# The attention stage written out as 71 steps without a loop on the engines, with constant waits and addresses

## Chip, cores and metric

One NeuronCore of a Trainium2 chip runs the whole program. The time is device microseconds (us) of one execution; the kernel before takes 2272.37 us (median of three runs, 2271.86 to 2276.11). Engines: PE (TensorE matmul), PEld (its weight loads, issued by the same sequencer), DVE (VectorE), ACT (ScalarE), POOL (GpSimd), SP (SyncE, which issues most DMAs).

## What is computed

One layer of a vision transformer on 64 images: patches of 16 x 16 pixels become 196 tokens plus a class token, then attention, then a mixture of experts.

```python
h = _L0_tok_ref(x, W, b, class_token, gamma, beta)   # patches @ W.T + b, class token, positions, layer norm
h = h + _L0_attn_ref(_layernorm(h), w_qkv, w_proj)   # 12 heads of 16, rotary, causal softmax
h = h + _L0_ffn_ref(_layernorm(h), Wsc, ...)         # two sets of 4 experts, routed, with a capacity
```

## The kernel before

The program has three stages on one core: `attention` (embedding, attention and the router's logits of all 64 images), `route` (ranks and lists of tokens per expert) and `experts` (twice, once for each set of experts). The change is in `attention` alone, and in the helpers at lines 81 to 169 that it calls.

`attention` is a software pipeline written by hand. One image is 200 rows (197 tokens, padded), as two tiles of 100. In step s each engine does its part for images s, s-1, ... s-7, each in another stage of its life: `step` (PE, L671 to 705; ACT, DVE, POOL and SP have their own) lists in a fixed order which stage of which image comes, such as `n1_turn(i(2))` (transpose the normalised rows of image s-2), `scores(i(4), 1)`, `qk(i(2), 0)`. There are 64 images and the last stage lags 7 steps, so there are 71 steps. Engines meet through semaphores that only count up; a wait in step s needs a value that is a linear function of the image's number. Buffers rotate over 8, 4, 3 or 2 copies.

`run_steps` (L145) emits the 71 steps of an engine. Steps 0 to 6 and 63 to 70 are written out with constants. Steps 7 to 62 are a loop on the engine of 7 iterations with 8 steps each: within it the image's number is a register expression, so a wait goes through `reg_wait` and an address through `bass.ds`.

```python
def run_steps(eng, body):
    for s in range(LOOP_FROM):
        body(Step(s, s))
    with eng.Fori(0, (LOOP_TO - LOOP_FROM) // UNROLL) as it:
        for c in range(UNROLL):
            body(Step(it * UNROLL + (LOOP_FROM + c), LOOP_FROM + c))
    for s in range(LOOP_TO, IMAGES + LAST):
        body(Step(s, s))
```

`reg_wait` (L126) waits for a register's value; on SP, and where `alone` is asked for, it adds a wait for the semaphore `started`. `alone` is set in `stats` on DVE (L891; the wait between `bn_stats` and `bn_aggr`) and in `causal` on POOL (L1067). In steps 7 to 62 a chunk of the experts' weights is also loaded (SP), split in two parts (ACT L815, POOL L1083) and stored (SP), one of 56 chunks in each step.

Lines that matter below: L499 `turn`, four transposes by PE, of the rows `n` at the start of a step and of `att` later in it; L174 to 176 `split3`, three matmuls for one product; L922 `n1_lo` (DVE), for which PE's `qk` waits; L902 and L903 in `stats` (DVE), two instructions on 100 x 2 elements; L971 `normalise` (DVE); L987 `residual` (DVE), once per image, in the step that is 6 after the image's own; L1064 `rope_sum` (POOL).

Of the kernel before, what the change touches and what calls it, by code (L numbers as in the profile page):

```python
# [30 lines left out]
IMAGES = 64  # L31
# [3 lines left out]
T = 100  # L35
ROWS = 2 * T
C = 192
KIN = 3 * PIX * PIX // 128
HEADS = 12
D = C // HEADS  # L40
# [40 lines left out]
UNROLL = 8  # L81
LOOP_FROM = 7
LOOP_TO = 63
# [3 lines left out]
assert LOOP_TO - LOOP_FROM == ALL_E * QE and LAST <= LOOP_FROM  # L87
# [6 lines left out]
VW = 32  # L94
# [3 lines left out]
class At:  # L98


    def __init__(self, n, u):
        self.n, self.u = n, u % UNROLL
        self.static = isinstance(n, int)

    def times(self, k, add):

        return self.n * k + add if self.static or k != 1 else self.n + add


class Step:  # L110
    def __init__(self, n, c):
        self.n, self.c = n, c
        self.static = isinstance(n, int)

    def image(self, lag):

        if self.static:
            j = self.n - lag
            return At(j, j) if 0 <= j < IMAGES else None
        return At(self.n - lag, self.c - lag)  # L120
# [41 lines left out]
def use_count(at, use, uses):  # L162

    lag, slot = divmod(uses[use], SLOTS)
    if at.static:
        return 0, uses_until(at.n + lag, slot, uses)
    mid = IMAGES // 2
    k = len(uses)
    return k, uses_until(mid + lag, slot, uses) - k * mid
# [38 lines left out]
def attention(nc, sb, sem, psum, x, w_emb, tok_rows, pos, gamma, beta, w_qk, w_v, w_proj, w_router, b_router,  # L208
# [3 lines left out]
    with ExitStack() as own:  # L212
# [29 lines left out]
        h_new = [buf(f"h_new{i}", [T, 2, C]) for i in range(UNROLL)]  # L242
# [10 lines left out]
        v_aug = [buf(f"v_aug{i}", [T, 2, HEADS * (D + 1) + VW - D - 1]) for i in range(UNROLL)]  # L253
# [74 lines left out]
        def bank_free(pe, at, use):  # L328

            s, uses = shared[use]  # L330
            k, add = use_count(at, use, uses)
            wait(pe, s, at, k, add - 1)

        def bank_over(eng, at, use):

            s, uses = shared[use]
            k, add = use_count(at, use, uses)
            wait(eng, s, at, k, add)

        def wait_dma(eng, sems, at, per, back=0):  # L340

            n = len(sems)
            if at.static:
                j = at.n - back
                if j >= 0:
                    eng.wait_ge(sems[j % n], per * (j // n + 1))
                return
            u = (at.u - back) % n
            assert per % n == 0 and UNROLL % n == 0
            reg_wait(eng, sems[u], (at.n - back) * (per // n) + (per - per // n * u))  # L350

        with nc.Block() as block:

            @block.sync
            def _(sp):
                def load_x(at):
                    if at is None:
                        return
                    wait(sp, xlo_done, at, 1, -1)
                    sp.dma_start(x_in[at.u % 2][:], x[bass.ds(at.n, 1)].rearrange("b p k t -> (b p) k t"))\  # L360
                        .then_inc(x_loaded[at.u % 2], 16)

                sp.dma_start(raw_emb, w_emb).then_inc(wemb_loaded, 16)
                load_x(At(0, 0))
# [48 lines left out]
                def load_stacks(at):  # L413

                    if at is None:
                        return
                    if at.static and at.n == 0:
# [12 lines left out]
                def store_rows(at):  # L430
                    if at is None:
                        return
                    wait(sp, n2_done, at, 1, 1)
                    rows = expert_in.rearrange("(b t p) c -> b p t c", b=IMAGES, t=2)
                    sp.dma_start(rows[bass.ds(at.n, 1), :, :, 0:C].rearrange("b p t c -> (b p) t c"), n2[at.u % 2][:])\
                        .then_inc(rows_stored[at.u % 2], 16)
                    rows = out.rearrange("(b t p) c -> b p t c", b=IMAGES, t=2)
                    sp.dma_start(rows[bass.ds(at.n, 1)].rearrange("b p t c -> (b p) t c"), h1[at.u % 2][:])\
                        .then_inc(rows_stored[at.u % 2], 16)

                def load_chunk(s):
                    if s.static:
                        return
                    c, p = s.n - LOOP_FROM, (s.c - LOOP_FROM) % 2
                    reg_wait(sp, chunk_lo, c + 1)
                    if s.c < LOOP_FROM + 2:
                        sp.wait_ge(chunk_out[p], 16)
                    sp.dma_start(w_raw[p][:], w_experts[bass.ds(c, 1)].rearrange("q p n -> (q p) n"))\
                        .then_inc(chunk_in[p], 16)

                def store_chunk(s):
                    if s.static:
                        return
                    c, p = s.n - LOOP_FROM, (s.c - LOOP_FROM) % 2
                    reg_wait(sp, chunk_lo, c + 3)
                    sp.dma_start(w_parts[bass.ds(c, 1)].rearrange("q p n -> (q p) n"),
                                 w_part[p][:].bitcast(F32).rearrange("p a n -> p (a n)")).then_inc(chunk_out[p], 16)
# [10 lines left out]
                run_steps(sp, step)  # L468
# [6 lines left out]
            def _(pe):  # L475
                def first_image(at, sem, count):

                    if at.static and at.n == 0:
                        pe.wait_ge(sem, count)
# [226 lines left out]
                run_steps(pe, step)  # L706
# [3 lines left out]
            def _(act):  # L710
# [47 lines left out]
                def values(at):  # L758
                    if at is None:
                        return  # L760
                    wait(act, v_done, at, 1, 1)
                    if at.static and at.n == 0:
                        act.wait_ge(ms, UNROLL)
# [45 lines left out]
                def chunk_hi_part(s):  # L809
                    if s.static:  # L810
                        return
                    c, p = s.n - LOOP_FROM, (s.c - LOOP_FROM) % 2
                    reg_wait(act, chunk_in[p], (c - p) * 8 + 16)
                    reg_wait(act, chunk_out[p], (c - p) * 8 + 16)
                    act.copy(w_part[p][:, 0, :], w_raw[p][:]).then_inc(chunk_hi, 1)  # L815
# [35 lines left out]
                run_steps(act, step)  # L851
# [3 lines left out]
            def _(dve):  # L855
# [36 lines left out]
                def stats(at, n, src):  # L892
# [4 lines left out]
                    wait(dve, bn[n], at, 1, 1, alone=True)  # L897
# [94 lines left out]
                def add_router_bias(at):  # L992
# [3 lines left out]
                    dve.tensor_tensor(logits[:, bass.ds(at.n * 2, 2), :],  # L996
# [23 lines left out]
                run_steps(dve, step)  # L1020
# [3 lines left out]
            def _(pool):  # L1024
                pool.memset(q_st[0][0:1].bitcast(F32), -1.0).then_inc(minus_set, 1)
                pool.memset(half[:], -0.5).then_inc(minus_set, 1)
                for i in range(UNROLL):
                    pool.memset(v_aug[i][:], 1.0).then_inc(ms, 1)
# [38 lines left out]
                def causal(at, unit):  # L1067
# [3 lines left out]
                    wait(pool, exp_done, at, UNITS, unit + 1, alone=True)  # L1071
# [6 lines left out]
                def chunk_lo_part(s):  # L1078
                    if s.static:
                        return  # L1080
                    c, p = s.n - LOOP_FROM, (s.c - LOOP_FROM) % 2
                    reg_wait(pool, chunk_hi, c + 1)
# [16 lines left out]
                run_steps(pool, step)  # L1099
# [736 lines left out]
```

## Time and profile before

| | |
|---|---|
| median of three runs | 2272.37 us |
| profiled execution, its own time | 2282.77 us |
| its span | 2281.0 us |
| PE busy | 1827.6 us (80%) |
| PE weight loads busy | 1634.3 us (72%) |
| DVE busy | 1549.4 us (68%) |
| POOL busy | 1416.5 us (62%) |
| ACT busy | 982.3 us (43%) |
| instructions traced | 61177 |

The page's 40 slices of 57 us show where the stages lie: PE is at 8 or 9 tenths from the third slice on (attention), at 1 and 0 for four slices after the middle (route), then at 8 or 9 again for most of the rest (experts).

```profile
PE   2799999899899898998999810019988889897996
DVE  3578878788788787887887368706555555564665
PEclk9799999999999999999999555559999999898998
```

A digit is a tenth of the slice; PEclk is the granted TensorE clock in tenths, where 10 tenths are 2.4 GHz and 5 are 1.2 GHz. Shares over the whole span say little about one stage; the stage is read by the windows further down.

### The profile page before, as it was taken

How to read it: one execution, taken by the hardware profiler on the slowest of the kernel's cores; microseconds unless marked ns; L12 is line 12 of the kernel's file. 1: busy time of each engine (PE TensorE's matmuls, PEld its weight loads, DVE VectorE, ACT ScalarE, POOL GpSimd, SP SyncE). 2: the span in 40 equal slices, each digit the busy share in tenths (PEclk: the TensorE clock that was granted, in tenths of full speed). 3: DMA queues.
4: the chain of work that ended last, by engine and by line, in shares of the span. 5: the costliest groups of instructions: out<-in, count | busy, mean ns of one | idle time of the engine just before them, and what ended most of it. 6: DMA issues, size and time to landing. Idle time of an engine off the chain costs nothing. (4 is left out here: it accounts for less than half of the span.)

```text
span 2281.0 us, 61177 instructions
## 1 busy us (share of the span) xinstructions
PE 1827.6 (80%) x18297; PEld 1634.3 (72%) x18297; DVE 1549.4 (68%) x3641; ACT 982.3 (43%) x1927; POOL 1416.5 (62%) x1727
## 2 busy tenths in 40 slices
PE   2799999899899898998999810019988889897996
PEld 2688878788788787887887610019877888896996
DVE  3578878788788787887887368706555555564665
ACT  2356656566566565665665400003323232232332
POOL 3456666666666666666665217756777777674564
PEclk9799999999999999999999555559999999898998
DMA  2445556556555565565564112032222552522642
GB/s 80 122 133 173 165 156 171 154 166 170 149 169 166 150 176 152 163 175 149 169 175 114 44 18 2 2 85 49 40 38 39 122 124 36 122 33 54 165 67 65
DMA packets 192583, 256.90 MB, mean 113 GB/s; under 512 B 72179, under 2 KB 151674, under 8 KB 192328
## 3 DMA queue, kind: packets, MB, share of 16 engines
q1 hardware_dynamic: 143048, 194.76, 31.5%
q0 software_dynamic: 34048, 24.54, 7.4%
q10 hardware_dynamic: 15232, 34.45, 5.4%
q8 instruction: 130, 2.13, 0.4%
q14 instruction: 125, 1.02, 0.1%
HBM read 314.85 MB, written 96.15 MB: 180 GB/s over the span
## 5 line engine op out<-in xcount | busy, mean ns | idle before, releaser
L958 DVE TENSOR_REDUCE s_row_max<-psum 100x4 f32<-100x800 f32 (+2 forms) x320 | 283.3, 901 | 60.3 <-PE psum L567 55.3
L794 ACT ACTIVATE s_p_k<-psum 100x800 f32<-100x800 f32 (+2 forms) x320 | 240.4, 775 | 136.8 <-PE psum L595 136.7
L1617 PE MATMUL psum<-s_e_w,s_e_act_hi 128*128 128x384 f32 x864 | 280.3, 389 | 22.0 <-DVE s_e_act_lo L1717 20.9
L1074 POOL TENSOR_SCALAR_AFFINE_SELECT s_p_k<-s_p_k 100x400 f32<-100x400 f32 (+2 forms) x320 | 193.1, 613 | 165.8 <-ACT s_p_k L794 165.5
L1677 ACT ACTIVATE s_e_act<-psum,s_e_b 128x256 f32<-128x256 f32 x444 | 182.8, 472 | 238.5 <-PE psum L176 215.7
L1039 POOL TENSOR_TENSOR s_rstd<-s_var_eps,s_minus_half 100x2 f32<-100x2 f32 x192 | 133.0, 693 | 209.1 <-DVE s_var_eps L903 209.1
L1538 POOL DMA_INDIRECT out_rows<-s_e_y,s_e_idx_out x140 | 226.0, 1614 | 52.6 <-issue 41.4
L174 PE MATMUL psum<-s_e_xt_hi,s_e_w 96*128 96x256 f32 x888 | 252.6, 284 | 0.0
L176 PE MATMUL psum<-s_e_xt_hi,s_e_w 96*128 96x256 f32 x888 | 249.6, 281 | 0.0
L175 PE MATMUL psum<-s_e_xt_lo,s_e_w 96*128 96x256 f32 x888 | 249.6, 281 | 0.0
L1666 ACT CAST s_e_xt_hi<-psum 96x512 fp32r<-96x512 f32 x76 | 44.2, 582 | 461.9 <-issue 255.4
L1525 POOL DMA_INDIRECT s_e_rows<-expert_in,s_e_idx_in x156 | 167.3, 1072 | 119.2 <-DVE s_e_scale L1697 56.2
L174 PE MATMUL psum<-s_wemb_hi,s_x_hi 128*100 128x192 f32 x768 | 205.9, 268 | 36.0 <-DVE s_x_lo L860 32.9
L1619 PE MATMUL psum<-s_e_w,s_e_act_lo 128*128 128x192 f32 x864 | 225.4, 261 | 0.0
L174 PE MATMUL psum<-s_w_hi,s_n1t_hi 128*100 128x384 f32 (+1 forms) x512 | 166.1, 324 | 68.8 <-DVE s_n1t_lo L922 68.8
L176 PE MATMUL psum<-s_wemb_hi,s_x_lo 128*100 128x192 f32 x768 | 200.5, 261 | 0.0
L175 PE MATMUL psum<-s_wemb_lo,s_x_hi 128*100 128x192 f32 x768 | 200.3, 261 | 0.0
L1617 PEld LDWEIGHTS psum<-s_e_w,s_e_act_hi 128*128 128x128 f32 x864 | 174.6, 202 | 35.8 <-DVE s_e_act_lo L1717 30.8
L1619 PEld LDWEIGHTS psum<-s_e_w,s_e_act_lo 128*128 128x128 f32 x864 | 177.4, 205 | 0.0
L1703 DVE TENSOR_TENSOR s_e_xt_lo<-psum,s_e_xt_hi 96x512 fp32r<-96x512 f32 x76 | 52.2, 687 | 176.5 <-ACT s_e_xt_hi L1666 176.2
L174 PEld LDWEIGHTS psum<-s_e_xt_hi,s_e_w 96*128 96x128 f32 x888 | 169.0, 190 | 0.1
L176 PEld LDWEIGHTS psum<-s_e_xt_hi,s_e_w 96*128 96x128 f32 x888 | 168.9, 190 | 0.0
(202 smaller groups left out, 5511.3 us busy)
## 6 DMA issues: line engine op xcount, KB each, us to landing
s_e_w<-w_parts ACTq DMA_DIRECT2D x152, 1152.0 KB
s_x_in<-in_x SPq DMA_DIRECT2D x64, 600.0 KB, 5.3
s_q_stack<-qk_dram SPq DMA_DIRECT2D x384, 75.0 KB, 2.6
s_k_stack<-qk_dram SPq DMA_DIRECT2D x384, 75.0 KB, 2.7
w_parts<-s_w_part SPq DMA_DIRECT2D x56, 384.0 KB
qk_dram<-s_qkt_hi SPq DMA_DIRECT2D x64, 300.0 KB, 2.7
qk_dram<-s_qkt_lo SPq DMA_DIRECT2D x64, 300.0 KB, 3.2
s_w_raw<-in_w_experts SPq DMA_DIRECT2D x56, 192.0 KB, 5.2
```

The costliest lines, as they stand in the source:

```text
L174: eng.matmul(out, a_hi, b_hi, start=first, stop=False)
L175: eng.matmul(out, a_hi, b_lo, start=False, stop=False)
L176: return eng.matmul(out, a_lo, b_hi, start=False, stop=last)
L794: ins = act.activation(dst.rearrange("p (s a) q -> p a s q", a=2), t_banks[:, :, at0:at0 + (b - a) * n].rearrange("p a (s q) -> p a s q", ...
L958: ins = dve.tensor_reduce(rmax[at.u % 2][:, t, 0:HEADS].rearrange("p (a s) -> p a s", a=2)[:, :, a:b], s_banks[:, :, at0:at0 + (b - a) * n ...
L1039: pool.tensor_tensor(rstd[n][:], var_eps[n][:], half[:], ALU.pow).then_inc(root_done[n], 1)
L1074: ins = pool.affine_select(out=d, in_=d, compare_op=ALU.is_ge, fill=0.0, base=0, pattern=[[0, 2 * (b - a)], [1, T]], channel_multiplier=-1)
L1525: pool.indirect_dma_start(rows[tile.p][:, n, :], None, expert_in, bass.IndirectOffsetOnAxis(ap=idx_in[tile.p][:, n:n + 1], axis=0), bounds ...
L1538: pool.indirect_dma_start(out, bass.IndirectOffsetOnAxis(ap=idx_out[tile.p][:, n:n + 1], axis=0), y[tile.p][:, n, :], None, bounds_check=N ...
L1617: pe.matmul(l2_bank[p][n], act_p[0][p][:, f, s], w2b[p][:, q, :, at:at + C], start=(f == 0), stop=False, skip_group_check=True)
L1619: mm = pe.matmul(l2_bank[p][n][:, 0, :], act_p[1][p][:, f, s], w2b[p][:, q, 0, at:at + C], start=False, stop=(f == FT - 1), skip_group_che ...
L1677: ins = act.activation(act_f[tile.p][:, f, :], l1_bank[k][:, i, :], ACT.Gelu, bias=b1b[tile.p][:, f:f + 1])
```

## The change

`At` and `Step` lose their register form, `run_steps` calls each step with a number, and every wait and address in `attention` is a constant. Order of the stages in a step, buffers, counts and the steps with a chunk (7 to 62) stay. `route` and `experts` keep their text.

```diff
-UNROLL = 8
-LOOP_FROM = 7
-LOOP_TO = 63
+BUFFERS = 8
+CHUNK_FROM = 7
...
 class Step:
-    def __init__(self, n, c):
-        self.n, self.c = n, c
-        self.static = isinstance(n, int)
+    def __init__(self, n):
+        self.n = n
 
     def image(self, lag):
 
-        if self.static:
-            j = self.n - lag
-            return At(j, j) if 0 <= j < IMAGES else None
-        return At(self.n - lag, self.c - lag)
+        j = self.n - lag
+        return At(j) if 0 <= j < IMAGES else None
+
+    def chunk(self):
+
+        c = self.n - CHUNK_FROM
+        return c if 0 <= c < ALL_E * QE else None
...
-def wait(eng, sem, at, k, add, most=None, alone=False):
-
-    v = at.times(k, add)
-    if at.static:
-        if most is not None:
-            v = min(v, most)
-        if v > 0:
-            eng.wait_ge(sem, v)
-    else:
-        reg_wait(eng, sem, v, alone)
-
-
-def run_steps(eng, body):
-    for s in range(LOOP_FROM):
-        body(Step(s, s))
-    with eng.Fori(0, (LOOP_TO - LOOP_FROM) // UNROLL) as it:
-        for c in range(UNROLL):
-            body(Step(it * UNROLL + (LOOP_FROM + c), LOOP_FROM + c))
-    for s in range(LOOP_TO, IMAGES + LAST):
-        body(Step(s, s))
+def wait(eng, sem, at, k, add, most=None):
+
+    v = k * at.n + add
+    if most is not None:
+        v = min(v, most)
+    if v > 0:
+        eng.wait_ge(sem, v)
+
+
+def run_steps(body):
+    for n in range(IMAGES + LAST):
+        body(Step(n))
...
-                    sp.dma_start(x_in[at.u % 2][:], x[bass.ds(at.n, 1)].rearrange("b p k t -> (b p) k t"))\
+                    sp.dma_start(x_in[at.u % 2][:], x[at.n:at.n + 1].rearrange("b p k t -> (b p) k t"))\
...
-                    wait(dve, bn[n], at, 1, 1, alone=True)
+                    wait(dve, bn[n], at, 1, 1)
...
-                    wait(pool, exp_done, at, UNITS, unit + 1, alone=True)
+                    wait(pool, exp_done, at, UNITS, unit + 1)
...
-                    reg_wait(pool, chunk_hi, c + 1)
+                    pool.wait_ge(chunk_hi, c + 1)
```

PE at the place where an iteration of eight steps ends and the next step begins (`embed`'s last product, then `n1_turn`); in the kernel before, the row behind the branch is the first step after the loop, and the branch goes back to a row that reads the same. Before:

```order
L174 MATMUL psum<-s_wemb_hi,s_x_hi 100x192
L175 MATMUL psum<-s_wemb_lo,s_x_hi 100x192
L176 MATMUL psum<-s_wemb_hi,s_x_lo 100x192
L150 REGISTER_ALU
L150 COMPARE_AND_BRANCH
L499 MATMUL psum<-s_identity,s_n 96x100 [waits n1_done,m_read]
L499 MATMUL psum<-s_identity,s_n 96x100 x3
```

With the change, the same place (lines are those of the changed file, L479 is `turn`):

```order
L158 MATMUL psum<-s_wemb_hi,s_x_hi 100x192
L159 MATMUL psum<-s_wemb_lo,s_x_hi 100x192
L160 MATMUL psum<-s_wemb_hi,s_x_lo 100x192
L479 MATMUL psum<-s_identity,s_n 96x100 [waits n1_done,m_read]
L479 MATMUL psum<-s_identity,s_n 96x100 x3
```

The branch and its register instruction are gone; the matmuls are the same in the same order. PE's program has 13702 instructions in place of 4198, DVE's 3365 in place of 1245.

DVE inside a step of the loop, from `patches_lo` through `stats2` (image s-1) to `normalise`. Before:

```order
L860 TENSOR_TENSOR s_x_lo<-s_x_in,s_x_hi 128x1200 [waits xhi_done]
L132 REGISTER_ALU
L958 TENSOR_REDUCE s_row_max<-psum 100x2x2 [waits s_done]
L895 BN_STATS s_stat<-s_h_new 100x6 [waits h_done]
L895 BN_STATS s_stat<-s_h_new 100x6
L899 BN_AGGR s_mv<-s_stat 100x2 [waits bn_done1,started]
L899 BN_AGGR s_mv<-s_stat 100x2
L902 TENSOR_SCALAR s_neg_mean<-s_mv 100x2 [waits mv_done1]
L903 TENSOR_SCALAR s_var_eps<-s_mv 100x2
```

With the change:

```order
L841 TENSOR_TENSOR s_x_lo<-s_x_in,s_x_hi 128x1200 [waits xhi_done]
L939 TENSOR_REDUCE s_row_max<-psum 100x2x2 [waits s_done]
L876 BN_STATS s_stat<-s_h_new 100x6 [waits h_done]
L876 BN_STATS s_stat<-s_h_new 100x6
L880 BN_AGGR s_mv<-s_stat 100x2 [waits bn_done1]
L880 BN_AGGR s_mv<-s_stat 100x2
L883 TENSOR_SCALAR s_neg_mean<-s_mv 100x2 [waits mv_done1]
L884 TENSOR_SCALAR s_var_eps<-s_mv 100x2
```

The register instruction and the wait for `started` are gone; no work is moved past other work.

## Rows read from the trace of the kernel before

**Rows 1.** Span and mean granted TensorE clock of the one core.

```profile
core 0: 2281.0 us, clock 0.901
```

**Rows 2.** Instructions of line L987 (once a step): duration min/median/max, first and last start.

```profile
L987 DVE TENSOR_TENSOR s_h<-psum,s_h_new x64: 556/557/560, 134.6 to 1316.3; 100x384 f32<-100x384 f32 x64
```

**Rows 3.** Windows: 57 steps; steps 13 to 14, 62 to 63, 63 to 64.

```profile
core 0: us, PE busy (x) PEld busy (x) DVE busy (x) ACT busy (x) POOL busy (x), PEclk, DMA share, GB/s
134.60:1217.38 1082.78, 1004.21 (x12087) 864.91 (x12086) 877.85 (x2052) 668.91 (x1254) 711.60 (x1026) 0.98 0.58 163
263.30:281.62 18.32, 17.36 (x215) 15.01 (x214) 15.28 (x36) 11.75 (x23) 12.54 (x19) 1.00 0.62 170
1199.11:1217.38 18.27, 17.27 (x215) 15.00 (x214) 15.29 (x36) 11.76 (x23) 12.54 (x19) 1.00 0.44 129
1217.38:1235.67 18.29, 17.34 (x215) 15.01 (x214) 14.01 (x36) 10.22 (x21) 9.89 (x18) 1.00 0.38 103
```

**Rows 4.** Windows, six steps in which the loop goes back: first, fifth, sixth, sum.

```profile
281.62:305.19 23.57, 20.10 (x216) 17.01 (x215) 15.56 (x36) 11.73 (x24) 12.14 (x19) 0.86 0.46 135
...
893.92:918.47 24.55, 20.21 (x216) 16.87 (x215) 15.57 (x36) 11.73 (x24) 12.11 (x19) 0.86 0.46 130
1047.02:1070.12 23.10, 18.98 (x216) 16.22 (x215) 15.57 (x36) 11.72 (x24) 12.75 (x19) 0.93 0.48 138
sum 143.72, PE 119.07 PEld 100.17 DVE 93.41 ACT 70.38 POOL 73.39; mean PE 19.84 PEld 16.70 DVE 15.57 ACT 11.73 POOL 12.23
```

**Rows 5.** Waits of PE in the 57 steps: us in total, times, longest.

```profile
PE psum L174 <- DVE s_n1t_lo L922: 60.6, 57, 2.3
PE psum L499 <- issue: 12.4, 6, 2.3
PE psum L499 <- DVE s_att L971: 4.8, 13, 0.4
```

**Rows 6.** The loop's own instructions on line L150, PE's and DVE's sequencer.

```profile
L150 PEldq COMPARE_BRANCH  x7: 83/3443/3710, 284.7 to 1202.1; - x7
...
L150 DVEq COMPARE_BRANCH  x7: 50/63/67, 287.9 to 1205.4; - x7
```

**Rows 7.** Windows inside the first of the six steps, columns as in rows 3.

```profile
286.40:288.40 2.00, 0.04 (x2) 0.05 (x2) 1.46 (x7) 0.37 (x1) 1.30 (x3) 1.00 0.44 119
288.40:295.40 7.00, 5.61 (x27) 4.57 (x28) 2.70 (x4) 3.28 (x5) 3.20 (x5) 0.52 0.55 162
295.40:305.20 9.80, 9.68 (x137) 8.29 (x136) 8.28 (x17) 5.42 (x12) 5.59 (x8) 1.00 0.41 123
```

**Rows 8.** Timeline of DVE at the same place: start us, us, instruction, idle before.

```profile
287.92 0.16 DVE L903 TENSOR_SCALAR s_var_eps<-s_mv 100x2 f32<-100x2 f32 x1
291.30 0.57 DVE L922 TENSOR_TENSOR s_n1t_lo<-psum,s_n1t_hi 96x400 fp32r<-96x400 f32 x1 [3.22 <-issue]
```

**Rows 9.** The branch that closes the experts' loops, PE's sequencer.

```profile
L1482 PEldq COMPARE_BRANCH  x54: 86/221/253, 1582.2 to 2277.5; - x54
```

**Rows 10.** Timeline of DVE in `stats2`: step 20 (in the loop), step 63 (written out).

```profile
390.94 0.61 DVE L895 BATCH_NORM_STATS2 s_stat<-s_h_new 100x6 f32<-100x192 f32 x2
391.66 0.25 DVE L899 BATCH_NORM_AGGREGATE s_mv<-s_stat 100x2 f32<-100x6 f32 x2
391.94 0.58 DVE L902 TENSOR_SCALAR s_neg_mean<-s_mv 100x2 f32<-100x2 f32 x1
392.44 0.64 DVE L903 TENSOR_SCALAR s_var_eps<-s_mv 100x2 f32<-100x2 f32 x1
...
1211.74 0.61 DVE L895 BATCH_NORM_STATS2 s_stat<-s_h_new 100x6 f32<-100x192 f32 x2
1212.38 0.25 DVE L899 BATCH_NORM_AGGREGATE s_mv<-s_stat 100x2 f32<-100x6 f32 x2
1212.66 0.17 DVE L902 TENSOR_SCALAR s_neg_mean<-s_mv 100x2 f32<-100x2 f32 x1
1212.74 0.58 DVE L903 TENSOR_SCALAR s_var_eps<-s_mv 100x2 f32<-100x2 f32 x1
```

More of the change, by code:

```diff
@@ L86 @@
 CONSTS = 12
-assert LOOP_TO - LOOP_FROM == ALL_E * QE and LAST <= LOOP_FROM
+assert CHUNK_FROM + ALL_E * QE <= IMAGES + LAST
 UNIT = [[("near", 0, 5, 0)], [("near", 5, 6, 0), ("far", 0, 2, T)], [("far", 2, 4, 0)], [("far", 4, 6, 0)]]
@@ L98, with __init__ @@
 class At:
-    def __init__(self, n, u):
-        self.n, self.u = n, u % UNROLL
-        self.static = isinstance(n, int)
-    def times(self, k, add):
-        return self.n * k + add if self.static or k != 1 else self.n + add
+    def __init__(self, n):
+        self.n, self.u = n, n % BUFFERS
 class Step:
-    def __init__(self, n, c):
-        self.n, self.c = n, c
-        self.static = isinstance(n, int)
+    def __init__(self, n):
+        self.n = n
     def image(self, lag):
-        if self.static:
-            j = self.n - lag
-            return At(j, j) if 0 <= j < IMAGES else None
-        return At(self.n - lag, self.c - lag)
+        j = self.n - lag
[3 more added lines that the diff above has]
+        return c if 0 <= c < ALL_E * QE else None
 started = []
@@ L164, in use_count @@
     lag, slot = divmod(uses[use], SLOTS)
[L165 to L169, printed above, removed]
+    return uses_until(at.n + lag, slot, uses)
 def split3(eng, out, a_hi, a_lo, b_hi, b_lo, first, last):
@@ L241, in attention @@
         xn = buf("xn", [T, 2, C])
-        h_new = [buf(f"h_new{i}", [T, 2, C]) for i in range(UNROLL)]
+        h_new = [buf(f"h_new{i}", [T, 2, C]) for i in range(BUFFERS)]
         stat = [buf(f"stat{i}", [T, 2, 6]) for i in range(3)]
@@ L252, in attention @@
         qkr = buf("qk_rot", [T, 2, 2 * C])
-        v_aug = [buf(f"v_aug{i}", [T, 2, HEADS * (D + 1) + VW - D - 1]) for i in range(UNROLL)]
+        v_aug = [buf(f"v_aug{i}", [T, 2, HEADS * (D + 1) + VW - D - 1]) for i in range(BUFFERS)]
         qkt = [buf("qkt_hi", [CH, 4, ROWS], F32R), buf("qkt_lo", [CH, 4, ROWS], F32R)]
@@ L330, in bank_free @@
             s, uses = shared[use]
-            k, add = use_count(at, use, uses)
-            wait(pe, s, at, k, add - 1)
+            count = use_count(at, use, uses) - 1
+            if count > 0:
+                pe.wait_ge(s, count)
         def bank_over(eng, at, use):
             s, uses = shared[use]
-            k, add = use_count(at, use, uses)
-            wait(eng, s, at, k, add)
+            eng.wait_ge(s, use_count(at, use, uses))
         def wait_dma(eng, sems, at, per, back=0):
[L342 to L350, printed above, removed]
+            j = at.n - back
+            if j >= 0:
+                eng.wait_ge(sems[j % len(sems)], per * (j // len(sems) + 1))
         with nc.Block() as block:
@@ L416, in load_stacks @@
                         return
-                    if at.static and at.n == 0:
+                    if at.n == 0:
                         sp.wait_ge(ones_in, 32 * STACKS)
@@ L467, in step @@
                     store_chunk(s)
-                run_steps(sp, step)
+                run_steps(step)
                 for i in range(2):
@@ L476, in first_image @@
                 def first_image(at, sem, count):
-                    if at.static and at.n == 0:
+                    if at.n == 0:
                         pe.wait_ge(sem, count)
@@ L705, in step @@
                     embed(i(0), 1)
-                run_steps(pe, step)
+                run_steps(step)
             @block.scalar
@@ L761, in values @@
                     wait(act, v_done, at, 1, 1)
-                    if at.static and at.n == 0:
-                        act.wait_ge(ms, UNROLL)
+                    if at.n == 0:
+                        act.wait_ge(ms, BUFFERS)
                     wait(act, pv_done, at, QUADS, -4 * QUADS)
@@ L809, in chunk_hi_part @@
                 def chunk_hi_part(s):
-                    if s.static:
+                    c = s.chunk()
+                    if c is None:
                         return
-                    c, p = s.n - LOOP_FROM, (s.c - LOOP_FROM) % 2
-                    reg_wait(act, chunk_in[p], (c - p) * 8 + 16)
-                    reg_wait(act, chunk_out[p], (c - p) * 8 + 16)
+                    p = c % 2
+                    act.wait_ge(chunk_in[p], (c - p) * 8 + 16)
+                    act.wait_ge(chunk_out[p], (c - p) * 8 + 16)
                     act.copy(w_part[p][:, 0, :], w_raw[p][:]).then_inc(chunk_hi, 1)
@@ L850, in step @@
                     norm3_rows(i(6))
-                run_steps(act, step)
+                run_steps(step)
             @block.vector
@@ L995, in add_router_bias @@
                     wait(dve, lg_done, at, 1, 1)
-                    dve.tensor_tensor(logits[:, bass.ds(at.n * 2, 2), :],
+                    dve.tensor_tensor(logits[:, at.n * 2:at.n * 2 + 2, :],
                                       o_bank[0:T, 0:2 * ALL_E].rearrange("p (t e) -> p t e", t=2),
@@ L1019, in step @@
                     stats1(i(0))
-                run_steps(dve, step)
+                run_steps(step)
             @block.gpsimd
@@ L1026, in _ @@
                 pool.memset(half[:], -0.5).then_inc(minus_set, 1)
-                for i in range(UNROLL):
+                for i in range(BUFFERS):
                     pool.memset(v_aug[i][:], 1.0).then_inc(ms, 1)
@@ L1078, in chunk_lo_part @@
                 def chunk_lo_part(s):
-                    if s.static:
+                    c = s.chunk()
+                    if c is None:
                         return
-                    c, p = s.n - LOOP_FROM, (s.c - LOOP_FROM) % 2
-                    reg_wait(pool, chunk_hi, c + 1)
+                    p = c % 2
+                    pool.wait_ge(chunk_hi, c + 1)
                     pool.tensor_tensor(w_part[p][:, 1, :], w_raw[p][:], w_part[p][:, 0, :].bitcast(F32), ALU.subtract)\
@@ L1098, in step @@
                     causal(i(5), 2)
-                run_steps(pool, step)
+                run_steps(step)
         clear(nc, used)
```

26 lines of the change are left out of this document (14 added, 12 removed).

## The prediction

> **What bounds the kernel now.** I read the span first [rows 1], then cut the attention stage into steps, then looked at who keeps PE waiting in the steps, and last at the instructions of the loop itself. The change touches attention alone, so only its steps matter.
>
> The residual add on DVE comes once a step [rows 2]; its start is my mark. From the mark of step 6 at 134.60 us to that of step 63 at 1217.38 us lie 57 steps, 1082.78 us or 19.0 us each [rows 3]. They are not alike. An ordinary step within the loop takes 18.32 us, of which PE is busy 17.36 us at the full 2.4 GHz: PE sets the pace, and what is left, 0.96 us, is one wait, of the query and key product for the low part of the normalised rows [rows 3, 5]. Six steps take 23.1 to 24.55 us, 143.72 us together, 23.95 us each [rows 4]. From the first to the sixth are 765 us, 153 us or eight steps from each to the next [rows 4], and each holds the point where an iteration of the loop ends and the next begins. Seven iterations have six such points.
>
> What happens there is seen in three views. PE stands still at the first transpose of the new step without any semaphore to blame ("issue"), 12.4 us over six times, 2.07 us each [rows 5], and its branch has a median record of 3443 ns against 83 ns for the one that falls through at the loop's end [rows 6]. DVE, too, has 3.22 us without a releaser at the point where it takes up the next iteration, although its own branch record is only 63 ns [rows 6, 8]; that makes the low part late, so PE waits longer for it: 60.6 us over 57 steps, less 51 x 0.96 = 49.0, leaves 11.6 us or 1.93 us for each of the six, 0.97 us over an ordinary step [rows 3, 5]. Then the clock: it is 1.00 while PE stands still, falls to the lower level as PE comes out of it (0.52 in the window of 7.00 us behind it), and is 1.00 again after [rows 7]. PE's work in the six steps is stretched to a mean of 19.84 us, 2.48 us more than 17.36 [rows 3, 4]. 2.07 + 0.97 + 2.48 = 5.52 us; the steps are 23.95 - 18.32 = 5.63 us longer. So the extra is explained.
>
> **The loop's jump (removed).** The change takes the six jumps away and puts nothing where they were; PE's matmuls and the other engines' work stand in the same order. What a step costs without a loop the trace shows: step 63 to 64 is written out in the kernel before and takes 18.29 us, and the one from loop to written-out code 18.27 [rows 3]. I take 18.28. Saving: 143.72 - 6 x 18.28 = 34.0 us. Of this, 18.2 us are standing still and 14.9 us (6 x 2.48) half clock, which goes only if the pauses do. Lower bound: 19 us, where the half clock stays; upper bound: all 34.0.
>
> What a jump costs is where the Trainium skill speaks against the change. The row shows 3443 ns on PE's branch and idle stretches of 2.07 and 3.22 us on two engines [rows 5, 6, 8]. "Advanced Engine Details and Errata", section "Control Flow Timing", gives about 108 ns for a compare-and-branch; by it the six would give back 0.65 us, an estimate, and the kernel would stay where it is. "Runtime: NRT & Kernel Launch", section "Instruction fetch mechanics", has the other side: code is fetched ahead in order, and a taken branch to a place that is no longer held waits for a fetch. The trace agrees with the second page here: 3443 ns where the loop's body is eight steps long, 221 ns in the experts' short loops [rows 6, 9].
>
> **Register waits and addresses (removed).** An ordinary step in the loop is 18.32, a written-out one 18.28: 0.04 us x 51 = 2.0 us. PE, the bound, keeps its instructions but not the register ones between them, and these lay beside its queue. Bounds: 0 (the written-out step has no weight chunk, which could be the whole difference) to 5, should the low part come earlier still; the wait it ends is 0.96 us a step, and I see nothing that shortens it by more than a tenth. SP loses its extra waits, but no PE wait names an SP transfer [rows 5], so that is 0.
>
> **The DVE's small instructions (shifted).** In 13 of the 57 steps PE waits a further 0.37 us for the normalised attention, 4.8 us together [rows 5]. In such a step the two instructions on 100 x 2 elements behind the statistics take 0.58 and 0.64 us; POOL works on the rotary sums just then. In the written-out step 63 they take 0.17 and 0.58 us: the aggregate starts 0.64 us after the statistics start there, 0.72 us in the loop, because the wait for "started" is gone, and the pair meets POOL at another moment [rows 10]. I take the written-out case, with the 4.8 us gone. It hangs on some 0.1 us between two engines, so the bounds are wide: 4.8 us gained, or the wait in every step, (57 - 13) x 0.37 = 16 us lost.
>
> **The weight chunks, the head and the tail.** Chunks stay in steps 7 to 62, written-out steps stay as they are, route and experts keep their text: 0. The fetch of the longer program is hidden behind PE's work, as within the eight straight steps of an iteration; if that cover fails, see the last rival.
>
> **Sum.** 34.0 + 2.0 + 4.8 = 40.8 us, which is also 1082.78 - 57 x 18.28. The profiled execution took 2282.77 us, 1.8 us more than its span; it would come to 2242.0 us. The runs without a profile have a median of 2272.37 us, 10.4 us less, and nothing says that the difference lies in the steps; so 2272.4 - 40.8 = 2231.6, say **2232 us**, 1.8% faster.
>
> **Rivals.** *The small instructions collide more often.* For it: the outcome hangs on 0.1 us. Against: the written-out step avoids it. As often as now: 2236 us; in every step: 34.0 + 2.0 - 16 = 20 us saved, 2252 us. *The half clock is not the pause's doing.* The six falls lie evenly apart, and a clock that falls by itself every eight steps would look alike; then only 40.8 - 14.9 = 25.9 us go, 2246 us. Against: each fall comes after the still stretch, not before [rows 7], and there is none at the place where a seventh would lie, 18.27 us and 1.00 as the loop is left [rows 3]. *The branch is cheap and the pause belongs to something that comes every eight steps*, such as buffers that come round; then the time stays at 2272 less 6 x 0.063 us. Against: PE's and DVE's idle time has no semaphore behind it [rows 5, 8], and buffers come round in written-out steps also. *Straight code is not delivered fast enough (slower).* Each of five engines now reads new code in all 71 steps. If once in a step an engine ran dry for as long as PE does at a jump, 2.07 us, the 57 steps would take 118 us more, less the 40.8: 2350 us, and PE would lose its clock besides. It decides from 40.8 / 57 = 0.72 us a step on. Against: in the loop the body of eight steps is straight code too, and PE has no "issue" wait in it besides the six [rows 5]. *The experts' loops move in memory*: should their jumps miss as attention's do, 54 of them would cost 54 x 2.07 = 112 us; now they take 0.22 us [rows 9], and their bodies are unchanged.
>
> **How the numbers follow.** Forecast as summed, 2225 to 2237: 72%. Collisions as often or more, 2236 to 2252: 14%. Half clock stays, 2246: 4%. More gained than summed (the low part earlier), 2215 to 2225: 5%. Nothing gained: 2%. Slower by straight code or by the experts' loops: 3%. The range takes the forecast, the milder collisions and half of the greater gains: **2221 to 2246 us**. A difference under 0.2%, 4.5 us, could hardly be told from no change. Faster 0.95, same 0.02, slower 0.03.
>
> **What would show it.** In the changed profile: no step of over 19 us between 135 and 1180 us, and 57 steps in 1042 us; no "issue" wait of PE at the transposes; a granted clock of 1.00 through the stage without the six falls; the second of the small instructions at 0.58 us and the first at 0.17 us in each step, and no wait for the normalised attention; the wait for the low part still at about 0.9 us a step. Wrong would be: still stretches without a releaser at other, regular places on PE or DVE (fetching), steps of 18.7 us (collisions), or a route or expert stage that is longer than now.

## The result, and the profile after

The changed kernel takes 2219.99 us (median of four runs, 2217.75 to 2222.03) beside 2274.24 us (2271.86 to 2278.86) of the kernel before: a ratio of 0.9748, 95% interval 0.9735 to 0.9762. That is faster, as forecast, but by 54 us and not by 41; the time lies 1 us under the range of 2221 to 2246.

The page of the changed kernel: PE and the granted clock in the same 40 slices as ahead of the prediction, now of 55.5 us.

```profile
PE   2799999999999999999998700059887987996996
...
PEclk9899999999999999999999555569999999898998
```

PE is at 9 tenths in every slice of attention's middle; the eights of the kernel before are gone. The windows that answer to [rows 3] (57 steps; steps 13 to 14; 63 to 64) and the waits of PE in the 57 steps that answer to [rows 5]:

```profile
133.46:1169.68 1036.22, 985.38 (x12087) 856.12 (x12086) 868.94 (x2053) 667.93 (x1254) 706.76 (x1026) 1.00 0.59 170
260.70:278.88 18.18, 17.29 (x215) 15.03 (x214) 15.26 (x37) 11.75 (x23) 12.43 (x19) 1.00 0.62 171
1169.68:1187.96 18.28, 17.32 (x215) 15.01 (x214) 14.01 (x36) 10.21 (x21) 9.85 (x18) 1.00 0.38 104
```

```profile
PE psum L158 <- DVE s_n1t_lo L903: 50.8, 57, 0.9
```

The 57 steps take 1036.2 us in place of 1082.8. One wait of PE is left, for the low part, 0.89 us a step; the "issue" waits and those for the normalised attention are gone, and the clock is 1.00 throughout. None of the 57 steps is over 18.2 us.

The DMA queues of kind "instruction" (packets, MB, share of the 16 DMA engines' time) in the 57 steps, of the kernel before, then of the changed one:

```profile
q8 instruction: 112, 1.84, 0.7%
q14 instruction: 102, 0.84, 0.3%
```

```profile
q8 instruction: 98, 1.61, 0.7%
q14 instruction: 58, 0.48, 0.2%
```

PE's program is over three times as long as before, and yet less code is moved in the steps, 2.09 MB in place of 2.68. The loop did not save the fetching of its body.

The two small instructions behind `stats2` on DVE (step 10; they answer to [rows 10]):

```profile
218.70 0.61 DVE L876 BATCH_NORM_STATS2 s_stat<-s_h_new 100x6 f32<-100x192 f32 x2
219.34 0.25 DVE L880 BATCH_NORM_AGGREGATE s_mv<-s_stat 100x2 f32<-100x6 f32 x2
219.62 0.17 DVE L883 TENSOR_SCALAR s_neg_mean<-s_mv 100x2 f32<-100x2 f32 x1
219.70 0.57 DVE L884 TENSOR_SCALAR s_var_eps<-s_mv 100x2 f32<-100x2 f32 x1
```

They stand as in the written-out step of the kernel before, 0.17 and then 0.57 us.

The rest of the gain is not in the steps. Windows of the last steps, of route (from the last residual add to the first expert tile) and of the experts, first of the kernel before, then of the changed one:

```profile
1217.38:1316.26 98.88, 88.45 (x866) 71.01 (x864) 46.78 (x110) 43.30 (x82) 30.24 (x55) 0.71 0.25 67
1316.26:1525.17 208.91, 13.29 (x49) 7.65 (x49) 123.73 (x302) 2.55 (x5) 118.74 (x127) 0.50 0.16 13
1525.17:2281.00 755.83, 644.39 (x4692) 622.18 (x4692) 433.69 (x1028) 228.30 (x521) 504.12 (x443) 0.93 0.39 77
```

```profile
1169.68:1266.06 96.38, 84.60 (x866) 67.83 (x864) 46.66 (x110) 43.36 (x82) 30.20 (x55) 0.74 0.25 68
1266.06:1465.40 199.34, 13.25 (x49) 7.60 (x49) 123.78 (x302) 2.57 (x5) 109.19 (x127) 0.50 0.17 13
1465.40:2220.30 754.90, 644.58 (x4692) 621.52 (x4692) 435.30 (x1028) 228.42 (x521) 503.81 (x443) 0.93 0.39 77
```

So the two spans, 2281.0 and 2220.3 us, differ by 60.7 us: 1.1 in the head (134.60 to 133.46), 46.6 in the 57 steps, 2.5 in the last ones, 9.6 in route, 0.9 in the experts. Route is 9.6 us shorter though no line of it was changed. The head, the last steps and the experts differ by no more than they do from kernel to kernel below, whatever was changed. (The profiled execution of the kernel before was 8.5 us over its median, that of the changed one 2.0, which is why 60.7 is more than the 54 us between medians.)

### The profile page after: what moved, and what is told of

Read it like the earlier page. It is cut to its first block and busy times, and to the rows that moved or that the text cites. A ratio compares the mean times of both kernels' runs of the same rounds, so it can differ in the third digit from the quotient of the medians.

```text
span 2220.3 us, 57137 instructions
## 1 busy us (share of the span) xinstructions
PE 1804.9 (81%) x18297; PEld 1621.6 (73%) x18297; DVE 1542.0 (69%) x3641; ACT 981.5 (44%) x1927; POOL 1401.7 (63%) x1727
## 5 line engine op out<-in xcount | busy, mean ns | idle before, releaser
L1599 PE MATMUL psum<-s_e_w,s_e_act_hi 128*128 128x384 f32 x864 | 280.2, 389 | 21.9 <-DVE s_e_act_lo L1699 20.8
L1034 POOL TENSOR_TENSOR s_h_new<-s_xn,s_beta 100x384 f32<-100x384 f32 x64 | 168.1, 2627 | 5.0
```

What stands on the lines that cost most here:

```text
L1034: pool.tensor_tensor(h_new[at.u][:], xn[:], b, ALU.add).then_inc(h_done, 1)
L1599: pe.matmul(l2_bank[p][n], act_p[0][p][:, f, s], w2b[p][:, q, :, at:at + C], start=(f == 0), stop=False, skip_group_check=True)
```

## The experiments

Three questions were put: do the jumps carry the cost, and whose; where does an ordinary step lose the 0.14 us between 18.32 and 18.18; and why is route shorter. Times of steps are sums or single steps between the residual adds. Most of these kernels ran once. How far that carries is seen where attention was left as it was: the 57 steps took 1082.8 and 1084.1 us in two kernels with the loop, 1036.2 and 1035.9 in two without, so a difference of 1 or 2 us in them says nothing.

**One jump in place of six.** The loop kernel with another length of its loop:

```diff
-UNROLL = 8
+UNROLL = 24
+BUFFERS = 8
...
-LOOP_TO = 63
+LOOP_TO = 55
+CHUNKS_TO = 63
```

> The loop kernel with 2 iterations of 24 steps (7 to 54) in place of 7 of 8, the other 8 steps written out: one jump back in place of six, register waits kept in 48 steps. Measured over the 57 steps from the residual add of step 6 to that of step 63 (1082.8 us before, 1036.2 us with the change). Theory (the jumps carry most of the saving): five of six jumps go, 5 x 5.63 = 28 us, and eight steps lose their register waits, about 1 us; collisions about as often as before: 1050 to 1056 us, one step of 23 to 24.6 us, one fall of the clock. Rival (pause and half clock come by themselves every eight steps, whatever the loop): 1078 to 1083 us and six long steps.

Its 57 steps, the step with the one jump, and the last of the eight steps that are now written out:

```profile
134.81:1187.81 1053.00, 991.96 (x12087) 857.09 (x12086) 874.21 (x2052) 670.01 (x1254) 712.57 (x1026) 1.00 0.59 167
577.01:601.62 24.61, 20.11 (x216) 16.81 (x215) 15.56 (x36) 11.87 (x24) 12.13 (x19) 0.86 0.46 135
1151.50:1169.67 18.17, 17.28 (x214) 15.00 (x214) 15.25 (x37) 11.72 (x24) 12.41 (x19) 1.00 0.63 170
```

1053.0 us, one long step and one fall of the clock, where the jump is. The cost goes with the number of jumps, and the clock does not fall by itself every eight steps. The last row already says what the prediction missed: a written-out step in the midst of the work takes 18.17 us, not 18.28.

**Whose jump.** `run_steps` writes the steps of chosen engines out, the others keep the loop; the counts of the semaphores are the same, so they fit together:

```diff
-def run_steps(eng, body):
+def run_steps(eng, body, straight=False):
+    if straight:
+        for s in range(IMAGES + LAST):
+            body(Step(s, s))
+        return
...
-                run_steps(pe, step)
+                run_steps(pe, step, True)
```

> The loop kernel, but PE alone has its 71 steps written out; DVE, ACT, POOL and SP still jump six times. Theory A (PE is held by its own jump and then again by DVE's, which ends later): PE takes up the transposes at once, but the low part of the rows comes at the same moment as before, some 5.6 us into the step, so PE only waits in another place, 3 us or more for the low part; the six steps stay at 23 to 24.5 us and the 57 steps at 1073 to 1083. Rival B (PE's own jump is the cost): the six steps fall to about 19 us and the 57 steps to about 1052.

> The loop kernel, but DVE alone has its 71 steps written out; PE still jumps six times. Theory A: PE's 2.07 us pause and the half clock behind it stay, the 0.97 us of extra wait for the low part goes: the six steps fall by about 1 us to 22.5 to 23.2. In the ordinary steps the wait for the started semaphore is gone on DVE, so the wait for the low part falls by 0.07 us a step (4 us) and the 13 collisions go (4.8 us): 57 steps in 1066 to 1070 us. Rival B (PE's jump carries all): six steps at 23.9, 57 steps at about 1074 us. If the DVE's jump carried all, the six steps would fall to about 19 us.

> The loop kernel with PE and DVE written out; ACT, POOL and SP still loop. Theory A (PE's and DVE's jumps are the cost, those of the other three lie beside other work): the long steps go, the clock stays at 1.00, and the 57 steps take 1036.2 plus 0.076 us a step for ACT's register waits, about 1041 us. Rival C (ACT's jump delays the high part of the rows by as much as DVE's did the low part): six steps of 20 to 22 us and 57 steps in 1052 to 1065 us.

PE alone written out: the 57 steps, the first long step, and PE's waits in the 57 steps.

```profile
135.89:1215.40 1079.51, 1002.63 (x12087) 864.50 (x12086) 875.28 (x2052) 669.60 (x1254) 711.59 (x1026) 0.98 0.58 163
282.47:306.24 23.77, 19.47 (x216) 16.47 (x215) 15.57 (x37) 11.77 (x24) 12.09 (x19) 0.86 0.46 135
```

```profile
PE psum L178 <- DVE s_n1t_lo L926: 73.9, 57, 4.6
```

The "issue" waits are gone and the six long steps are as long as before, 143.2 us together in place of 143.7: PE stands just as long, up to 4.6 us, for the low part, and the clock falls as before. DVE alone written out, the same views:

```profile
135.53:1196.07 1060.54, 998.52 (x12087) 861.63 (x12086) 871.21 (x2053) 668.91 (x1254) 715.97 (x1026) 0.99 0.59 166
281.65:303.52 21.87, 19.05 (x215) 16.25 (x214) 15.89 (x37) 11.64 (x23) 12.63 (x19) 0.92 0.50 144
```

```profile
PE psum L178 <- DVE s_n1t_lo L926: 47.8, 56, 1.0
PE psum L503 <- issue: 13.2, 6, 2.4
```

PE's own pause stays, 13.2 us over six times, and the low part is in time. The six steps take 19.9 to 22.1 us, about 1 us less than expected of theory A, and the 57 steps 6 us less: PE has no long wait for the low part behind its pause, the granted clock of the step shown is 0.92 and not 0.86, and in the step of 19.9 us it does not fall at all. With both written out, the 57 steps, the one step that stands out, and ACT in it:

```profile
133.10:1177.90 1044.80, 991.12 (x12087) 856.76 (x12086) 871.29 (x2053) 668.75 (x1254) 714.30 (x1026) 1.00 0.59 168
736.89:757.67 20.78, 18.85 (x215) 16.27 (x214) 16.26 (x36) 11.66 (x23) 12.46 (x19) 0.92 0.62 182
```

```profile
742.27 0.51 ACT L819 CAST s_w_part<-s_w_raw 128x384 fp32r<-128x384 f32 x1 [1.53 <-DMA s_w_raw<-in_w_experts]
```

1044.8 us is 4 more than the 1041 of theory A. The six steps are down to 18.3 to 18.6 us, but the one behind the fourth of them takes 20.8: ACT waits 1.53 us in it for a chunk of the experts' weights, which SP, still in its loop, loads; PE then waits 1.8 us for the low part, and the clock falls.

So the two jumps lie over each other, and DVE's ends later. In the six long steps writing out PE alone saves 0.5 us, which is nothing, DVE alone 14.4, both 33.2, and the whole change 34.7. In the 57 steps the savings are 3, 22, 38 and 47 us; what is more than in the six lies in ordinary steps, and for PE alone it is chance: PE waits 6 times for the normalised attention in place of 13.

**What is left per step: the waits of DVE and ACT.** With PE alone written out an ordinary step stays at 18.3 us, so PE's own register waits cost nothing that shows. With PE and DVE written out an ordinary step takes 18.26 us, 0.08 over the changed kernel. One more kernel writes ACT out too.

> The loop kernel with PE, DVE and ACT written out; POOL and SP still loop, with six jumps each. With PE and DVE alone an ordinary step took 18.26 us, the 57 steps 1044.8 us, and the steps at the jumps up to 20.8 us. Theory (the rest of the register waits' cost, 0.08 us a step, and the lengthened steps at the jumps are ACT's): ordinary steps of 18.18 us, none over 18.6, 57 steps in 1036 to 1038 us. Rival (POOL's register waits, or its jump, carry them): 18.2 to 18.26 us a step and 57 steps in 1040 to 1045 us.

```profile
134.61:1171.38 1036.77, 985.25 (x12087) 855.60 (x12086) 869.47 (x2052) 667.72 (x1254) 710.38 (x1026) 1.00 0.59 170
```

1036.8 us, ordinary steps of 18.18 us, none over 18.6. With POOL and SP still looping and jumping, all but 0.6 us of the gain in the steps is there; the longest step, 18.56 us, is again the one behind the fourth, in which ACT waits 0.98 us for a chunk of weights. The 0.08 us are ACT's. They stand in PE's busy time (991.1 and 985.3 us in the two kernels, of which the step of 20.8 us explains some 1.5), not among its waits.

To see which waits matter, first on DVE, the changed kernel was given an always fulfilled second wait where the loop had one. It makes the wait that matters an instruction of its own in front of the work.

```diff
+                    dve.wait_ge(started[0], 16)
                     wait(dve, bn[n], at, 1, 1)
```

> The changed kernel, with the extra wait for the started semaphore put back in the statistics on DVE (three times a step, always fulfilled; it makes the wait between the two statistics instructions an instruction of its own). Theory: it alone gives back 0.07 us a step at the wait for the low part (0.96 us in place of 0.89) and the collision with POOL in some of the steps, as before: 57 steps in 1036.2 + 4.2 + 0 to 6 = 1040 to 1047 us, with the first of the two small instructions of stats2 at 0.58 us again. Rival (the register values carry the cost, not the extra wait): 1036 to 1037 us.

The 57 steps, PE's waits, and DVE in step 10:

```profile
136.05:1182.67 1046.62, 986.09 (x12087) 855.61 (x12086) 872.02 (x2053) 668.43 (x1254) 708.17 (x1026) 1.00 0.60 168
```

```profile
PE psum L158 <- DVE s_n1t_lo L904: 55.2, 57, 1.3
PE psum L479 <- DVE s_att L953: 5.4, 12, 0.4
```

```profile
221.63 0.61 DVE L876 BATCH_NORM_STATS2 s_stat<-s_h_new 100x6 f32<-100x192 f32 x2
222.34 0.25 DVE L881 BATCH_NORM_AGGREGATE s_mv<-s_stat 100x2 f32<-100x6 f32 x2
222.63 0.57 DVE L884 TENSOR_SCALAR s_neg_mean<-s_mv 100x2 f32<-100x2 f32 x1
```

A needless wait at three places of a step costs 10.4 us, as the theory had it. The aggregate starts 0.71 us after the statistics, as in the loop, in place of 0.64; the first small instruction takes 0.57 us again; the wait for the low part is 0.97 us a step again (55.2 / 57), and the wait for the normalised attention is back, 12 times, 5.4 us. No register is involved. On ACT two places were tried, the exponentials and the values' copy:

```diff
+                    if unit == 0:
+                        act.wait_ge(started[0], 16)
                     wait(act, t_done, at, UNITS, unit + 1)
```

> The changed kernel, with a wait for the started semaphore (always fulfilled) in the exponentials of unit 0 on ACT, set so that the wait for the scores becomes an instruction of its own before the activation, as it was in the loop. Theory: the exponentials start about 0.08 us later behind PE's scores, the values copied behind them too, and PE's transposes of the router's rows wait for these: about 0.076 us a step, 57 steps in 1040 to 1041 us. Rival (that delay came from the register instruction on PE itself): 1036 to 1037 us.

```diff
+                    act.wait_ge(started[0], 16)
                     wait(act, v_done, at, 1, 1)
```

> The changed kernel, with the always fulfilled wait for the started semaphore in the values' copy on ACT (values), set so that the wait for PE's values becomes an instruction of its own before the copy, as the register wait made it in the loop. Theory: the copy starts 0.07 to 0.08 us later behind PE's values, PE's transposes of the router's rows wait for the bank it reads, and a step takes about 18.25 us: 57 steps in 1040 to 1041 us in place of 1036.2. Rival (the 0.08 us a step of the looping ACT, POOL and SP lies elsewhere): 1036 to 1037 us.

The first gave 1036.1 us, nothing: the exponentials come 0.06 us later, but the copy behind them waits for PE's values anyway. That guess was wrong. The second gave 1038.5 us, 0.04 us a step: half of ACT's 0.08. Where the other half lies among ACT's waits was not settled.

**Route, and the place of DVE's code.** In the runs so far route took 209 us with some kernels and 199 with others, nothing between. All with 199 had DVE's program at 3365 instructions, whether PE, ACT and POOL were written out or looped; those with 209 had another length of it. The stage holds a loop on DVE (26 steps of a bisection), beside which POOL issues scatters of lists. POOL in this stretch, in the kernel before, then in the changed one:

```profile
1407.25 1.41 POOL L1220 DMA_INDIRECT lists<-s_place_id  x1 [0.30 <-issue]
1408.97 0.97 POOL L1220 DMA_INDIRECT lists<-s_place_id  x1 [0.30 <-issue]
```

```profile
1357.24 0.97 POOL L1202 DMA_INDIRECT lists<-s_place_id  x1 [0.30 <-issue]
1358.52 0.97 POOL L1202 DMA_INDIRECT lists<-s_place_id  x1 [0.30 <-issue]
```

DVE's loop, one register instruction per iteration, first and last start, in the same order:

```profile
L1363 DVEq FUSED_REGOPS  x26: 44/44/58, 1362.0 to 1437.0; - x26
```

```profile
L1345 DVEq FUSED_REGOPS  x26: 44/44/56, 1312.0 to 1392.4; - x26
```

An iteration takes 75.0 / 25 = 3.00 us before and 80.4 / 25 = 3.22 us after. DVE became slower there, and POOL faster: before, every second scatter takes 1.41 us, two per iteration, in step with DVE; after, nearly all take 0.97. POOL's scatters last beyond the bisection, and the first expert tile comes 21.8 us behind the last of them in both, so they set the stage's end. To test place against all else, idle instructions were put on DVE where it waits for the constants:

```diff
+                for _ in range(128):
+                    dve.wait_ge(started[0], 16)
                 dve.wait_ge(const_loaded, 16 * CONSTS)
```

(144 of them in the kernel before; two waits make one instruction.)

> The kernel before, with 72 instructions on DVE that do nothing (always fulfilled waits, put where DVE idles for the constants), so that DVE's later code starts at the same place within 256 instructions as in the changed kernel. Attention stays as it is (57 steps in 1080 to 1085 us). Theory (where DVE's bisection loop in route lies in its code decides the loop's pace, and with it how POOL's scatters run beside it): an iteration of the bisection takes 3.2 us in place of 3.0, POOL's scatters in this stretch come 1.28 us apart in place of 1.5, and from the last image's residual add to the first expert tile 199 to 200 us pass in place of 209: 10 us less in all. Rival (it is the attention stage's end that sets the phase between the two engines): 209 us and no gain.

> The changed kernel, with 64 such instructions on DVE. The place of the bisection loop is now the one of the kernel with the extra waits on DVE (57 steps 1046.6 us, route 209 us) counted within 128 instructions, but another one counted within 256. Theory (place decides, with a period of 128 or less): iterations of 3.0 us and 209 us for route, 10 us more than the changed kernel. If the period is 256 or more, either pace is possible. Rival (the attention's end sets the phase): 199 us. Attention stays at 1036 us for the 57 steps.

The changed kernel with its DVE code moved by 64 instructions: last residual add, first expert tile, bisection.

```profile
L970 DVE TENSOR_TENSOR s_h<-psum,s_h_new x64: 556/557/560, 135.4 to 1266.3; 100x384 f32<-100x384 f32 x64
...
L1650 ACT CAST s_e_xt_hi<-psum x76: 581/582/585, 1475.2 to 2206.4; 96x512 fp32r<-96x512 f32 x76
...
L1347 DVEq FUSED_REGOPS  x26: 44/44/56, 1312.1 to 1387.1; - x26
```

Attention is the same to 0.3 us in its 57 steps (1035.9) and ends at the same time to 0.2 us, iterations take 75.0 / 25 = 3.00 us again, and route 1475.2 - 1266.3 = 208.9 us: the 9.6 us are lost by moving code alone, and the attention's end has no part in it. The other run did not bring the gain to the kernel before: 2279.2 us beside 2279.56 (ratio 1.0, interval 0.9988 to 1.0012), iterations of 2.97 us, route 208.8 us. The place that gives the slower loop was not hit by counting instructions within 256 (1245 + 72 and 3365 differ by 2048). So: where DVE's code lies decides, shown for the changed kernel; the rule for it stays open.

**A version that beats both.** PE's last wait, 0.89 us a step, is for the low part, and DVE does statistics (`stats1`) just ahead of it. Once the statistics were moved behind the low part as a whole, once only their second half (`moments`):

```diff
                     n1_lo(i(2))
+                    stats1(i(1))
...
-                    stats1(i(0))
```

> The changed kernel, with the statistics of the embedded rows (stats1) moved on DVE from the end of a step to behind the low part (n1_lo) of the next. PE now waits 0.89 us a step for the low part, which stands behind these statistics. If that wait is what is left of PE's idle time and nothing else takes its place: the low part starts about 0.6 us earlier, 57 x 0.6 = 34 us less, about 2186 us. Rival: the statistics come 1 us later, and with them POOL's affine and rotary sums, for which PE's later transposes then wait: 0 to 0.3 us a step gained, 2203 to 2220 us.

```diff
                     ins.then_inc(bn[n], 1)
+
+                def moments(at, n):
...
                     wait(dve, bn[n], at, 1, 1)
...
                     n1_lo(i(2))
+                    moments(i(1), 0)
```

> The changed kernel, with the low part (n1_lo) put on DVE between the first statistics instructions (bn_stats) of the embedded rows and the rest of them. The low part starts about 0.4 us earlier, the rest of the statistics about 0.5 us later. If only the wait for the low part matters: 57 x 0.4 = 23 us less, about 2197 us. Rival: POOL's chain behind the statistics is then late by the same: 2210 to 2220 us.

PE's waits in the 57 steps, of the first kernel, then of the second:

```profile
PE psum L479 <- DVE s_att L952: 32.1, 57, 1.0
PE psum L158 <- DVE s_n1t_lo L903: 16.5, 57, 0.3
```

```profile
PE psum L158 <- DVE s_n1t_lo L908: 19.1, 57, 0.3
```

The 57 steps of the second:

```profile
133.67:1138.43 1004.76, 985.49 (x12087) 855.81 (x12086) 839.21 (x2053) 663.72 (x1254) 682.59 (x1026) 1.00 0.62 175
```

The first gained nothing, less than even its rival had (57 steps 1036.1 us, 2224.69 us in all): two thirds of the wait are gone, and come back in another place, the normalised attention. The second takes 1004.8 us for the 57 steps and 2189.77 us in all beside 2278.74 in the same set, ratio 0.9608 (0.9582 to 0.9633): 31 us in the steps on top of the change, more than the 23 expected, with no new wait.

## Why the prediction was right and wrong

**Right: what the loop's jumps cost.** The six long steps became ordinary ones and gave 34.7 us beside 34.0 in the sum. The account by still stretches and half clock held: cutting the jumps to one left one long step and one fall of the clock. The reading that DVE's pause lay behind PE's was right, but the two are no separate prices, as 2.07 and 0.97 in the account suggest: PE's jump alone was worth nothing, DVE's alone 14 us.

**Right: the small instructions.** In all steps of the changed kernel the pair runs at 0.17 and 0.57 us and PE never waits for the normalised attention. The cause named, the extra wait for "started", was shown by putting it back. That it is POOL's rotary sums which lengthen the pair is argued from their lying over each other in time; no run moved POOL alone.

**Wrong: the size of the register waits.** The step that failed is "an ordinary step in the loop is 18.32, a written-out one 18.28", 2.0 us with an upper bound of 5. An ordinary written-out step takes 18.18 us, so the term is 0.14 x 51 = 7.1 us, and over all 57 steps 46.6 us went and not 40.8. Half of the 0.14 is the wait for the low part, 0.96 to 0.89 us, within the tenth that the prediction allowed. The other half came out of PE's busy time, 17.36 to 17.29 us a step, which the prediction took as given: "PE, the bound, keeps its instructions". The sentence that register instructions "lay beside" PE's queue was true of PE and missed the others: 0.07 us a step lay on DVE, in the chain ahead of the low part, and 0.08 on ACT.

Both sample steps were poor ones. In the step of 18.27 us PE still waits 1.00 us for the low part: the statistics ahead of it belong to the loop's last step, with the extra wait. The step 63 to 64 takes 18.28 us in the changed kernel too. It is no ordinary step: DVE has no next image to split, POOL's sum ahead of the rotary ones takes 1.02 us in place of 2.67, and so these start 1.65 us earlier and meet DVE at another point. POOL's sums and PE's transposes of `att` in the changed kernel, in step 13 to 14 (from 260.70 us), then in step 63 to 64 (from 1169.68 us):

```profile
273.06 2.24 POOL L1045 TENSOR_TENSOR s_qk_rot<-s_roped 100x192 f32<-100x192 f32 x4
275.76 0.29 PE L479 MATMUL psum<-s_identity,s_att 100*96 100x100 f32 x1
```

```profile
1180.39 2.24 POOL L1045 TENSOR_TENSOR s_qk_rot<-s_roped 100x192 f32<-100x192 f32 x4
1184.90 0.35 PE L479 MATMUL psum<-s_identity,s_att 100*96 100x100 f32 x2
```

The transposes come 15.22 us into the step in place of 15.06. The first small instruction of `stats2`, ahead of the normalised attention, takes 0.76 us there, and 0.75 in the kernel before. The pair of 0.17 and 0.58 us that the prediction read, at 1212 us, is not that of its sample step. It noted that the sample had no weight chunk and took it for a reason to gain less; it was a reason to distrust it both ways.

**Wrong: "route and experts keep their text: 0".** Their text did stay, their place did not. Route gave 9.6 us that no term of the sum held. The prediction had the place of code in one rival, for the experts' loops and as a loss. These 9.6 us are luck: 64 idle instructions on DVE take them back. Without them the median would lie near 2230, and without the 5.8 us more from the steps near 2226; it took both misses to leave the range. The case that the prediction had for 2215 to 2225, the low part earlier still, explains only some 4 us of it.

**Rivals.** Half clock of its own accord, a cheap branch, and straight code delivered too slowly are all refuted: with 57 steps written out, and the buffers coming round every eight steps as before, PE has no "issue" wait, at 1.00 clock. The small instructions never collide, and the experts' loops cost nothing more (754.9 us beside 755.8). A jump cost 34.7 / 6 = 5.8 us here, the half clock behind it included. "Runtime: NRT & Kernel Launch" of the Trainium skill says in "Instruction fetch mechanics" that code is fetched ahead in order and that a taken branch to code no longer held waits for a fetch. These runs agree. "Advanced Engine Details and Errata" of the Trainium skill gives about 108 ns for a compare-and-branch, in "Control Flow Timing". That is not what a jump cost here.

## What to carry to other kernels

Where a loop's body is long, look at the first step behind each jump on every engine, and price the pause of the one that ends last; removing the jump on the busiest engine alone may give nothing. A saving read from a sample step is only as good as the sample: take a step with the same neighbours on all engines, not one at the end of a pipeline. And when an unchanged stage changes its time, compare it instruction by instruction before calling it noise: here two stages of the same text differ by 10 us.

## What was not expected of the hardware

A wait that is always fulfilled is not free where it stands beside another one: on DVE it put 0.07 us between two dependent instructions, in 57 steps 10.4 us with the waits that followed. Code written out was no more to fetch than a loop of eight steps: 2.09 MB of instructions in the 57 steps in place of 2.68. And a loop of 26 iterations on DVE ran at 3.00 or 3.22 us an iteration by where DVE's code lies; beside the faster loop every second of POOL's scatters took 1.41 us, beside the slower one nearly all took 0.97, so that the slower loop goes with the shorter stage, 199 us in place of 209. That moving code switches between the two was shown; that it is DVE's pace which holds up the scatters is only argued from their times.
